# First pass of a two-norm convolution kernel: one load per four rows of all channels, and the kept half of x reordered by DMA

### What is the reference?

```python
def _gn(v, G=16, eps=1e-5):            # group norm: 16 groups of 2 channels, over the whole image
    g = v.reshape(B_, G, C_ // G, H_, W_)
    m = jnp.mean(g, axis=(2, 3, 4), keepdims=True)
    s = jnp.var(g, axis=(2, 3, 4), keepdims=True)
    return ((g - m) / jnp.sqrt(s + eps)).reshape(v.shape)

def _wavelet_pyramid(x, levels=3):     # 3x3 blur, kept at every second point, into the top left quarter
    result = x
    for level in range(levels):
        sh, sw = (H // 2 ** level, W // 2 ** level)
        temp = result[:, :, :sh, :sw].reshape(B * C, 1, sh, sw)
        approx = jax.lax.conv_general_dilated(temp, K, window_strides=(1, 1), padding='SAME', ...)
        down = approx[:, :, ::2, ::2]
        result = result.at[:, :, :sh // 2, :sw // 2].set(down)
    return result

x = x + _wavelet_pyramid(_gn(x))       # x: (8, 32, 512, 512) float32
x = x + conv3x3(_gn(x), L1_conv_weight, 32 -> 32 channels, padding 1) + L1_conv_bias
```

### Which lines change?

The first pass's loads take the order (channel, row): one transfer for four rows of every channel, 8 KB contiguous in HBM for a channel, into 128 partitions, in place of two transfers of 64 partitions. The matrices of the first pass (shift, blur of level 0, sum over the group) get versions for this order. The left half of the first 16 groups goes into `x_top` by four transfers from SBUF to SBUF per group, which put it into the other order, in place of GpSimd's copy. SyncE issues them three groups behind the loads. As the slots now hold the wrong order, the second pass loads all 32 groups again; the first six of these loads wait for the first pass to be done with the slot.

```diff
+def reading_order(p):
+    return p // Q, p % Q
 ...
-FIRST_COLUMNS = 2 * P
+FIRST_COLUMNS = 4 * P
 ...
+        def read_group(queue, g):
+            for b in range(NB):
+                row = Q * (NB * g + b)
+                queue.dma_start(xs[:, g % SLOTS, b, PAD:], x[:, row:row + Q, :]).then_inc(xs_in[g % SLOTS], 16)
 ...
+            def keep_top(g):
+                sp.wait_ge(*xs_need(g))
+                for r in range(Q):
+                    sp.dma_start(x_top[row_parts(r), NB * g:NB * g + NB, PAD:], xs[r:P:Q, g % SLOTS, :, PAD:PAD + WQ]
+                                 ).then_inc(top_kept[g % SLOTS], 16)
+
+            LAG = 3
             for g in range(G):
 ...
                 if g >= SLOTS:
                     sp.wait_ge(h_ready[0], g - SLOTS + 1)
                     sp.wait_ge(squared, g - SLOTS + 1)
-                    sp.wait_ge(top_kept, min(g - SLOTS + 1, GT))
-                load_group(sp, g, g % SLOTS, 0, xs_in[g % SLOTS])
-
-            for n in range(KEPT, G):
-                sp.wait_ge(low_ready, n - SLOTS + FIRST_SPLITS)
+                    if g - SLOTS < GT:
+                        sp.wait_ge(*kept_need(g - SLOTS))
+                read_group(sp, g)
+                if LAG <= g < GT + LAG:
+                    keep_top(g - LAG)
+
+            for n in range(G):
+                if n < SLOTS:
+
+                    sp.wait_ge(h_ready[0], G - SLOTS + n + 1)
+                    sp.wait_ge(squared, G - SLOTS + n + 1)
+                else:
+                    sp.wait_ge(low_ready, n - SLOTS + FIRST_SPLITS)
                 load_group(sp, ORDER[n], slot(n), WQ if ORDER[n] < GT else 0, raw_in[slot(n)])
 ...
+            for g in range(GT - SLOTS, GT):
+                v.wait_ge(*kept_need(g))
             join(0)
 ...
-            for i in range(GT):
-                g.wait_ge(*xs_need(i))
-                nc.gpsimd.tensor_copy(x_top[:, NB * i:NB * i + NB, PAD:], xs[:, i % SLOTS, :, PAD:PAD + WQ]
-                                      ).then_inc(top_kept, 1)
-
 ...
-                if n >= KEPT:
-                    act.wait_ge(*raw_need(n))
+                act.wait_ge(*raw_need(n))
```

More of the change, by code:

```diff
@@ L48, in matrices, with same_channel, same_group, blur @@
     p = np.arange(P)
+    half = P // 2
     c, r = channel_row(p)
[L50 to L57, removed]
+    to = r[None, :]
+    def same_channel(ci):
+        return ci[:, None] == c[None, :]
+    def same_group(ci):
+        return ci[:, None] // 2 == c[None, :] // 2
+    def blur(ci, ri):
+        row = ri[:, None]
+        middle = ((row == 0) & (to == 0)) | ((row == 2) & (to == 1))
+        side = ((row == 1) & (to <= 1)) | ((row == 3) & (to == 1))
+        carry = (row == 3) & (to == 0)
+        return [(same_channel(ci) * (middle / 8 + side / 16))[:, :half], (same_channel(ci) * carry / 16)[:, :half]]
+    def pick(ci):
+        return p[:, None] == ci[None, :] // 2 * 2
+    ca, ra = reading_order(p)
     eye = p[:, None] == p[None, :]
-    centre = same_c & ((row + to // 2 * 2) % Q - to % 2 == 1)
-    half = P // 2
+    centre = same_channel(c) & ((r[:, None] + to // 2 * 2) % Q - to % 2 == 1)
     first = (r == 0)[:, None]
-    return np.concatenate([blur[:, :half], carry[:, :half], pick, same, eye, centre, first], 1).astype(np.float32)
-FIRST_COLUMNS = 2 * P
+    return np.concatenate([pick(ca), pick(c), *blur(ca, ra), *blur(c, r), same_group(ca), same_group(c), eye,
+                           centre, first], 1).astype(np.float32)
+FIRST_COLUMNS = 4 * P
 def weight_rows(weight):
@@ L101, in pyramid_conv @@
     PARTS = len(PART_ORDER)
-    KEPT = SLOTS
-    ORDER = [*range(G - KEPT, G), *range(G - KEPT)]
+    WRAP = SLOTS
+    ORDER = [*range(G - WRAP, G), *range(G - WRAP)]
     FIRST_BLOCK = NB * ORDER[0]
     def slot(n):
-        return (G - KEPT + n) % SLOTS
+        return (G - WRAP + n) % SLOTS
     with ExitStack() as ctx:
@@ L134, in pyramid_conv @@
         sums = ctx.enter_context(nc.psum_tensor("sums", [P, 8, W], F32))
-        blur_w, carry_w = matrix[:, 0:HALF], matrix[:, HALF:P]
-        pick_w, same_w, eye, centre = (matrix[:, P * i:P * i + P] for i in range(1, 5))
-        first_row = matrix[:, 5 * P:5 * P + 1]
+        pick_read_w, pick_w, blur_read_w, blur_later_w, same_read_w, same_w, eye, centre = (
+            matrix[:, P * i:P * i + P] for i in range(8))
+        first_row = matrix[:, 8 * P:8 * P + 1]
         h1_size = H_SLOTS[1] * NB * LW[1]
@@ L157, in level_out @@
             return pyr[:, 2 * i:2 * i + 2, PAD:PAD + LW[l]]
-        shifts = sums[:, 7, 0:2]
+        shifts_read, shifts = sums[:, 7, 0:2], sums[:, 7, 2:4]
         totals = sums[:, 7, 8:12]
@@ L190, in pyramid_conv @@
         raw_in = [sem(f"raw_in{s}") for s in range(SLOTS)]
-        top_kept = sem("top_kept")
+        top_kept = [sem(f"top_kept{s}") for s in range(SLOTS)]
         shift_picked = sem("shift_picked")
@@ L262, in xs_need, with kept_need @@
         def xs_need(g):
-            return xs_in[g % SLOTS], 16 * 2 * NB * (g // SLOTS + 1)
+            return xs_in[g % SLOTS], 16 * NB * (g // SLOTS + 1)
+        def kept_need(g):
+            return top_kept[g % SLOTS], 16 * Q * (g // SLOTS + 1)
         def raw_need(n):
-            return raw_in[slot(n)], 16 * 2 * NB * ((n - KEPT) // SLOTS + 1)
+            return raw_in[slot(n)], 16 * 2 * NB * (n // SLOTS + 1)
         def ring_tile(rings, s):
@@ L277, in pyramid_conv @@
         above_tile = (None, above_b, -1)
-        WRAP = KEPT
         batches = []
@@ L386, in _ @@
             v.wait_ge(shift_picked, 1)
-            link(nc.vector.tensor_copy(shift, shifts[:, 0:1]))
-            nc.vector.tensor_scalar(minus_shift, shift, -1.0, None, ALU.mult).then_inc(shift_ready, 1)
+            nc.vector.tensor_scalar(minus_shift, shifts_read[:, 0:1], -1.0, None, ALU.mult).then_inc(shift_ready, 1)
+            nc.vector.tensor_copy(shift, shifts[:, 0:1])
             for g in range(G):
@@ L778, in blur @@
                 ring, to = h_rings[l], blur_sums(l, i)
+                both_w = blur_read_w if l == 0 else blur_later_w
+                blur_w, carry_w = both_w[:, 0:HALF], both_w[:, HALF:]
                 at = NB * (i % H_SLOTS[l])
@@ L800, in _ @@
             pe.wait_ge(first_in, 16)
+            nc.tensor.matmul(shifts_read, pick_read_w[0:C, :], first_x[:], start=True, stop=True)
             nc.tensor.matmul(shifts, pick_w[0:C, :], first_x[:], start=True, stop=True).then_inc(shift_picked, 1)
@@ L805, in _ @@
                     pe.wait_ge(part1_ready, 1)
-                    nc.tensor.matmul(totals, same_w, part1, start=True, stop=True).then_inc(total1_ready, 1)
+                    nc.tensor.matmul(totals, same_read_w, part1, start=True, stop=True).then_inc(total1_ready, 1)
                 blur_step(0, g)
```

### What does the profiler show before the change?

One profiled execution on the slowest core, in us unless ns is written; L12 is line 12 of the kernel. 1 busy time (PEld: TensorE's weight loads), 2 busy tenths in 40 slices (PEclk: granted clock), 3 DMA queues, 4 the chain that ended last, 5 costly groups with the idle time before them and its releaser, 6 DMA issues.

```text
span 488.6 us, 8114 instructions; the slowest of 8 cores (484.2 to 488.8 us)
## 1 busy us (share of the span) xinstructions
PE 371.3 (76%) x2819; PEld 247.8 (51%) x2819; DVE 313.4 (64%) x518; ACT 308.1 (63%) x300; POOL 38.7 (8%) x51
## 2 busy tenths in 40 slices
PE   0448555865755663137999999999999999999992
PEld 0113222332322222013789667899876556789981
DVE  1767787865655587879847556667666675757520
ACT  0645554744555453795678767988788776877621
POOL 0422111200000011720000000000000000000000
PEclk9967697688779796559999999999999999999997
DMA  6998889989878820003879999999999999986455
GB/s 133 202 210 193 195 202 193 207 193 200 210 202 186 203 72 1 0 1 41 129 189 196 163 214 166 207 180 185 210 273 250 259 244 254 279 261 201 142 144 136
DMA packets 56408, 87.06 MB, mean 178 GB/s; under 512 B 9904, under 2 KB 18480, under 8 KB 56368
## 3 DMA queue, kind: packets, MB, share of 16 engines
q1 hardware_dynamic: 37696, 52.98, 55.8%
q10 hardware_dynamic: 18672, 33.56, 23.3%
HBM read 52.95 MB, written 33.55 MB: 177 GB/s over the span
## 4 chain that ended last, share of the span: by engine, by line
PE 47%; SPq 30%; issue 8%; DVE 5%; ACT 3%; ACTq 2%; DMA 2%; POOL 2%; DVEq 0%; POOLq 0%
PE sums L836 47%; SPq L259 29%; ACTq L771 2%; DMA xs<-x 2%; POOL pyr L640 1%; ACT work L765 1%; DVE x_top L513 1%; DVE x_top L540 1%; ACT x_top L746 0%; ACT work L701 0%; DVE x_top L531 0%; DVE hs L361 0%; DVE work L361 0%; DVE hs L365 0%; POOL small L655 0%
## 5 line engine op out<-in xcount | busy, mean ns | idle before, releaser
L836 PE MATMUL sums<-x_top,w_high 128*64 128x512 f16 x1530 | 204.5, 379 | 4.3 <-DVE x_top L540 3.3
L836 PEld LDWEIGHTS sums<-x_top,w_high 128*64 128x64 f16 x1530 | 134.8, 109 | 40.7 <-issue 5.9
L836 PE MATMUL sums<-x_top,w_low 128*64 128x512 f16 x765 | 121.2, 379 | 0.0
L701 ACT ACTIVATE work<-xs,small 128x1024 bf16<-128x1024 f32 (+1 forms) x48 | 68.5, 1428 | 66.4 <-DMA xs<-x 66.4
L781 PE MATMUL sums<-work,matrix 128*64 128x512 f32 x64 | 44.7, 788 | 70.7 <-DVE work L365 70.7
L765 ACT ACTIVATE work<-sums,small 128x2048 f32<-128x2048 f32 (+3 forms) x35 | 67.3, 1923 | 35.9 <-PE sums L836 24.3
L361 DVE TENSOR_TENSOR work<-xs 128x1024 f32<-128x1024 f32 x32 | 49.6, 1550 | 58.2 <-DMA xs<-x 53.9
L513 DVE TENSOR_TENSOR x_top<-xs,x_top 128x1024 f16<-128x1024 f32 (+1 forms) x33 | 56.4, 1708 | 35.4 <-ACT x_top L732 35.3
L836 PEld LDWEIGHTS sums<-x_top,w_low 128*64 128x64 f16 x765 | 69.5, 109 | 18.3 <-issue 0.8
L732 ACT CAST x_top<-xs 128x2048 f16<-128x2048 f32 (+1 forms) x32 | 47.0, 1469 | 19.8 <-issue 15.7
L725 ACT ACTIVATE xs<-xs,small 128x2048 f32<-128x2048 f32 (+1 forms) x32 | 52.9, 1657 | 1.5 <-POOL small L655 1.5
(11 more groups left out here) (131 smaller groups left out, 307.7 us busy)
## 6 DMA issues: line engine op xcount, KB each, us to landing
xs<-x SPq DMA_DIRECT2D x336, 128.0 KB, 4.2
out<-work ACTq DMA_DIRECT2D x116, 256.0 KB, 11.0
xs<-x SPq DMA_DIRECT2D x128, 64.0 KB, 9.1
out<-work ACTq DMA_DIRECT2D x8, 192.0 KB, 7.7
out<-work ACTq DMA_DIRECT2D x8, 128.0 KB, 2.4
out<-work ACTq DMA_DIRECT2D x8, 64.0 KB, 4.2
matrix<-mats SPq DMA_DIRECT2D x1, 192.5 KB, 3.6
w_raw<-w_rows SPq DMA_DIRECT2D x1, 192.0 KB, 4.1
```

What stands on the lines that cost most here:

```text
L701: ins = nc.scalar.activation(unused_squares[:, g % 2, :, cols], src, ACT.Square, bias=minus_shift, accum_out=square_stats[:, at:at + 1])
L836: mm = nc.tensor.matmul(sums[half_m, NB * (j % 2) + i, :], weights[:, kx, half_m], rows[part][:, kx + PAD - 1:kx + PAD - 1 + W], start=(kx ...
```

### What were the times without the change?

| | |
|---|---|
| median of 2 runs | 517.62 us (494.98 to 540.26) |
| the profiled execution's own time | 490.49 us |
| its span | 488.6 us (cores: 484.2 to 488.8) |
| busy: PE / DVE / ACT / POOL | 371.3 / 313.4 / 308.1 / 38.7 us |
| HBM read / written | 52.95 / 33.55 MB |
| chain that ended last | PE 47%, SPq 30%, issue 8%, DVE 5% |

### What was predicted before the run?

The DMA engines were taken to bound the first pass: loads plus copies, 160 to 213 us against 174, the middle some 12 us more. Taking 8 us of loss, it went from 490.5 to 499 us, range 478 to 524.

### Faster or slower?

Slower: a run takes 0.83% more time than it did.

The changed kernel is slower by 0.8%: its time over that of the kernel before is 1.0083, 95% interval 1.0061 to 1.0105. A ratio can differ by some tenths of a per cent from the quotient of the times beside it. So no fine difference is read from it; the experiments profile both kernels again on one chip.

What follows compares the result with a forecast made beforehand.

Steps and rivals of the forecast that it cites:

- the issuing of loads held the first pass before: First pass: 256 loads of 128 KB, one every 0.64 us, 5.1 us of a group's 5.4; the change halves load issues.
- the contiguous piece of 8 KB in HBM deserves little credit: First pass's loads: packets stay at 2 KB, as every row still lands in its own partition, so little gain was expected.
- the DMA engines become the limit: First pass: with engines full, 205 to 247 GB/s, 4.2 to 5.1 us for the 1.05 MB of a group.
- reading six groups again costs nothing: After the first pass: 48 issues, about 31 us, where the DMA is idle for some 45 us; should cost nothing.
- The price of the copies: First 16 groups: 512 packets of 1 KB each, at half to all of 0.10 us, 1.6 to 3.1 us a group.
- The sum: First pass: 16 x (5.8 to 8.2) plus 16 x (4.2 to 5.1) us, together 160 to 213 against 174.

Runs made afterwards that it cites:

- the first pair of profiles: One profiled execution each of the kernel before (490.5 us) and the unedited changed kernel (499.5 us), taken ahead of the follow-up experiments.

### Why was the prediction wrong in one step?

The measured outcome, 0.8% slower, comes from the transfers inside SBUF. Fewer and larger loads end the first pass 16.4 us earlier; 64 copies of 128 KB, on DMA engines that these loads keep full, take back 21.1 us. With the copies alone taken out, on one chip (B in what follows; A is the other one used), the kernel fell from 500.9 to 481.9 us, where the kernel before took 490.9, and the end of its first pass moved from 181.8 to 160.7 us, against 177.1 before.

- **That the issuing of loads held the first pass before: right.** The prediction read this from a rate that stayed at 195 to 200 GB/s while the DMA share moved between 0.95 and 0.81, and from 0.60 us for an issue. From the first to the last of the 256 issues it was 0.68 us each in the mean (1.5 to 173.8 us), and 8 of these are the whole 5.4 us of a group. With four loads of 256 KB per group in the old order, and nothing else changed, the pass ended at 161.4 us in place of 177.1, and the kernel took 480.8 us (ratio 0.976). The Trainium skill says in DMA: Bandwidth & Descriptors, under the anatomy of one DMA (for GpSimd's path), that many descriptors can be emitted before their number shows in the cost of generating them. The traces agree for loads that SyncE issues: one of 64 rows took 0.598 us to issue, one of 128 rows 0.64 to 0.66 in the changed kernel.
- **That the contiguous piece of 8 KB in HBM deserves little credit: right.** Loads with pieces of 8 KB ended the first pass at 160.7 us, loads with pieces of 2 KB at 161.4, 4.8 us for a group in both. What they share is four issues for a group.
- **That the DMA engines become the limit, with 4.2 to 5.1 us for the loads of a group: right.** The share rose to 1.0 and above, and the loads took 4.8 us alone, 5.0 in the changed kernel's second half, where the last copies still ran.
- **That reading six groups again costs nothing: right within what was measured.** Added alone to the kernel before, on chip A, it gave a ratio of 1.003 (0.995 to 1.011), and the first convolution came 43.7 us after the end of the first pass with it as without it. An effect on the convolutions themselves is not settled (below).
- **The price of the copies: wrong, and this is the step that failed.** The prediction took half to all of a store packet's 0.10 us for a copy packet of 1 KB and added that in full to the loads: 1.6 to 3.1 us for a group, 26 to 50 us for the 16. Measured are 21.1 us over 16 groups, 1.3 us for each, or 0.041 us a packet (21.1 x 16 engines / 8192 packets): under the low end of what was taken for a bound. It was not the packet that was priced too high but the adding. In the packets' records between 20 and 85 us, mean of the 8 cores, a copy packet took 0.082 us, inside the range taken. But a load packet beside the copies took 0.119 us, where it took 0.142 without them, and the engines' share rose from 1.01 to 1.08 (core 4). Both fit copies that run in part in time which a load packet otherwise spends waiting; what it waits for no run here separates.
- **The sum: closer than its terms, by luck.** In the middle of their ranges it had 149 us for the loads and 38 for the copies, 12 us above the 174 of the kernel before, and 8 were forecast. Measured, the loads alone come to 158 us (174 less 16.4) and the copies to 21.1, together 179. The loads were 9 us dearer than the middle and the copies 16 to 17 us cheaper. What is left is 4.7 us, which is the measured move of the end of the first pass on chip B; in the first pair of profiles it was 3.0, and 0.8% of 491 us is 4. The range of 478 to 524 us was also narrower than its own sum, which gives 476 to 529.

The Trainium skill, DMA: Bandwidth & Descriptors, under why small descriptors are slow, says that transfers from SBUF to SBUF don't suffer the penalty of small ones as those with HBM do. The traces agree: a copy packet of 256 bytes took 0.018 us, one of 1 KB 0.082 us, so a packet of a quarter of the bytes cost no more for a byte. The Trainium skill, DMA: Bandwidth & Descriptors, under where 436 GB/s comes from, has 435 GB/s as what binds transfers from SBUF to SBUF; by it the copies would come to an estimated 19 us. The pass grew by 21.1 us, about 400 GB/s for 8.4 MB; the copy packets' own time, 8192 x 0.082 us on 16 engines, is 42 us, so that the agreement holds for what they added and not for how long they ran.

It is the bytes of the copies, more than their number, that count: with a quarter of the bytes in as many transfers, packets and waits, group 15 of the 32 was reached 4.4 us behind the kernel without copies (chip A), with all of them 17.7 us (chip B). So their ratio of 0.25 is a rough one.

Not settled: on chip A the kernel without the copies gained nothing (502.6 us against 497.4, ratio 1.014, 0.998 to 1.030), though six of its cores ended the first pass 7 to 10 us earlier than was usual for the kernel before. Its convolutions took 266 to 273 us there, against 256 to 258 in the two profiles of the kernel before. In the trace the DMA moved less in this stretch (199 to 208 GB/s between 240 and 440 us, against 214 to 223), and ScalarE waited 11 to 21 us for its stores to land, against 0 to 5; with a quarter of the copied bytes, also on chip A, it was 195 to 209 GB/s and 6 to 23 us. Why the DMA moved less, the chip or the kernel, was not tried. So the 21.1 us, and the 19 us in the time of the kernel, are shown on chip B alone; on chip A the changed kernel itself was not run, and only the 4.4 us for a quarter of the bytes are shown.

Also open is whether reading six groups again lengthens the convolutions. On chip B they took 259 us in the mean in the changed kernel and 261 in it without the copies, which both read again, but 257 in the kernel before and 258 in the one with four loads, which do not. In the first pair of profiles there was no such difference (257 in both). So on chip B, where the ratio was 1.017 (1.005 to 1.029), some 3 us of the changed kernel's loss lie behind the first pass.

### What carries over to other kernels?

A transfer rate that stays the same on all cores while the DMA engines' share goes up and down points at the issuing queue; merging loads into fewer and larger ones is then the change to try alone, and whether a merge lengthens the contiguous piece in HBM is a second matter. Before paying for the new layout with transfers inside SBUF, look whether the same number of issues is to be had in the old layout: here four loads of one row each needed no reordering and gave 2.4%. Work given to the DMA is cheap only where the engines are idle: 6.3 MB read again after the first pass gave a ratio of 1.003 (0.995 to 1.011), 8.4 MB copied during it cost 21 us. And the time of a packet is not what it adds to a full stream: here a copy packet took 0.082 us and added 0.041.

### What did the runs show of the hardware?

Copies from SBUF to SBUF of 1 KB rows added 21.1 us for 8.4 MB on top of full queues of loads, about 400 GB/s; the loads alone ran at 217 to 262 GB/s in the stretches shown. Load packets of 2 KB got shorter beside them, 0.119 us in place of 0.142.

With the issue limit gone, the cores can drift apart, and the time is that of the slowest. The first pass ended within 3.3 to 4.5 us of each other on the 8 cores in the three profiles with 256 loads of 128 KB. With 128 loads of 256 KB it ended within 15 to 21 us in four profiles (20.6 in the changed kernel's first, 167.5 to 188.1; 20.7 with four loads in the old order, 147.0 to 167.7) and within 2.4 to 8.0 us in three.

VectorE's pair sum of 128 x 1024 float32 took 1.88 us in the mean between 15 and 85 us while GpSimd copied, and 1.23 us in the changed kernel, where it did not; with GpSimd's copies put back and the transfers inside SBUF out it took 1.88 us again (core 4). Nobody waited for it here.
